# Fill products of a state-space stage in separate parts, and the dt rows held twice

## The diff under test

Each fill of TensorE is now issued in parts: XH and Z in two (one for each half of the contraction), CONV in four (one for each tap, the halo columns with the last), PROJ in four, the others in one. Each part has a tile of its own in the step, and only the last part signals. The order of the fills is changed (YT now follows DELTA, and DUT stands between the first and the other Z fills), and with it the tables of the three engines. The products with skips move from the second state of a step to the sixth. The weights of the dt rows stand in columns 0 to 15 and again in 96 to 111 of the projection, so that proj is 112 partitions high instead of 80, and wdt is loaded twice; the DELTA products use partitions 0 to 15 and 96 to 111 in turn, two of them issued one after the other. The store of y and the store of C are issued later in a step.

```diff
--- before.py
+++ after.py
 LN_EPS = 1e-5
 DI, DS, DC, R = 512, 16, 4, 16
 ND = DI // P
-X_DT, X_B, X_C = 0, 32, 64
-XPW = X_C + DS
+X_DT, X_B, X_C, X_DT2 = 0, 32, 64, 96
+XPW = X_DT2 + R
...
-                           [(xp_t[:, z, k, X_DT:X_DT + R], 0, R), (xp_t[:, z, k, X_B:X_B + DS], R, R + DS),
+                           [(xp_t[:, z, k, X_DT:X_DT + R], 0, R), (xp_t[:, z, k, X_DT2:X_DT2 + R], 0, R), (xp_t[:, z, k, X_B:X_B + DS], R, R + DS),
...
-        wdt = sb("wdt", [R, 2, DI], FP32)
+        wdt = sb("wdt", [XPW, 2, DI], FP32)
...
-        order = [(u, j) for u in range(STEPS + 2) for j in range(FILLS)
+        sequence = [*range(XH, YT), *range(PROJ, Z), *range(YT, PROJ), Z, *range(DUT, DUT + NTB), *range(Z + 1, DUT)]
+        order = [(u, j) for u in range(STEPS + 2) for j in sequence
                  if (2 <= u if YT <= j < PROJ else u < STEPS)]
...
-        PE_AT = {1: XH, 3: XH + 1, 5: XH + 2, 7: XH + 3,
-                 9: CONV, 12: CONV + 1, 15: CONV + 2, 18: CONV + 3,
-                 20: YT, 21: YT + 1, 23: YT + 2, 24: YT + 3,
-                 27: PROJ, 30: BT, 31: DELTA, 33: DELTA + 1, 40: DELTA + 2, 41: DELTA + 3,
-                 48: Z, 49: Z + 1, 51: Z + 2, 52: Z + 3,
-                 54: DUT, 55: DUT + 1, 57: DUT + 2, 58: DUT + 3}
+        parts = {j: KD if j < CONV or Z <= j < DUT else DC if j < YT else ND if j == PROJ else 1 for j in sequence}
+        PE_FROM = {0: XH, 2: XH + 1, 4: XH + 2, 6: XH + 3,
+                   8: CONV, 12: CONV + 1, 16: CONV + 2, 20: CONV + 3,
+                   28: PROJ, 33: BT, 34: DELTA, 40: DELTA + 2,
+                   44: YT, 45: YT + 1, 46: YT + 2, 47: YT + 3, 48: Z,
+                   50: DUT, 51: DUT + 1, 52: DUT + 2, 53: DUT + 3, 54: Z + 1, 56: Z + 2, 58: Z + 3}
+        PE_AT = {k + part: (j, part) for k, j in PE_FROM.items() for part in range(parts[j])}
+        SKIP_AT = 5
         SILU, SOFTPLUS = FILLS, FILLS + 1
         ACT_AT = {5: XH, 7: XH + 1, 9: XH + 2, 11: XH + 3,
-                  23: YT, 24: SILU, 25: YT + 1, 26: YT + 2, 28: YT + 3,
-                  31: PROJ, 34: BT, 38: SOFTPLUS, 46: SOFTPLUS + 1,
-                  52: Z, 53: Z + 1, 55: Z + 2, 56: Z + 3,
-                  57: DUT, 58: DUT + 1, 60: DUT + 2, 61: DUT + 3}
+                  27: SILU, 35: PROJ, 37: BT, 39: SOFTPLUS, 45: SOFTPLUS + 1,
+                  48: YT, 49: YT + 1, 50: YT + 2, 51: YT + 3, 53: Z,
+                  54: DUT, 55: DUT + 1, 56: DUT + 2, 57: DUT + 3, 59: Z + 1, 61: Z + 2, 63: Z + 3}
         JOIN = FILLS
-        DVE_AT = {11: CONV, 14: CONV + 1, 17: CONV + 2, 20: CONV + 3,
-                  32: DELTA, 33: DELTA + 1, 37: JOIN, 38: JOIN + 1,
-                  41: DELTA + 2, 42: DELTA + 3, 45: JOIN + 2, 46: JOIN + 3}
-        DU_AT = 46
+        DVE_AT = {11: CONV, 15: CONV + 1, 19: CONV + 2, 23: CONV + 3,
+                  34: DELTA, 35: DELTA + 1, 37: JOIN, 38: JOIN + 1,
+                  40: DELTA + 2, 41: DELTA + 3, 43: JOIN + 2, 44: JOIN + 3}
+        DU_AT = 44
         GATE_AT = 2
...
-                    sp.dma_start(wdt[:, z], dtw_scr[z]).then_inc(w_in, 16)
+                    for first in (X_DT, X_DT2):
+                        sp.dma_start(wdt[first:first + R, z], dtw_scr[z]).then_inc(w_in, 16)
...
-                        if h == 4 and s > 0:
-                            store_y(s - 1)
-                        if h == 4 and s + 1 < STEPS:
+                        if h == 6 and s + 1 < STEPS:
                             store_c(s + 1)
+                    if s > 0:
+                        store_y(s - 1)
                     if s == STEPS // 2 - 2:
...
-                def fill(s, j):
+                def fill(s, j, part):
 
                     z, b, p, c = where(s if s < STEPS else 0)
                     q, f = s % 2, number[s, j]
                     bank = ps_a[:, f % NA]
-                    if f >= NA:
+                    first, final = part == 0, part == parts[j] - 1
+                    if f >= NA and first:
                         evacuated(pe, f - NA)
                     if j < CONV:
-                        if j == XH:
+                        if j == XH and first:
                             pe.wait_ge(xn_in[q], 16 * (s // 2 + 1))
                             pe.wait_ge(win_in, 16 * 2 * (z + 1))
-                        for k in range(KD):
-                            last = nc.tensor.matmul(bank, win[:, k, j * P:(j + 1) * P], xn[:, q, k], start=k == 0, stop=k == KD - 1)
+                        last = nc.tensor.matmul(bank, win[:, part, j * P:(j + 1) * P], xn[:, q, part], start=first, stop=final)
                     elif Z <= j < DUT:
                         tb = j - Z
-                        for k in range(KD):
-                            last = nc.tensor.matmul(bank, xn[:, q, k, tb * P:(tb + 1) * P], win[:, k, DI:2 * DI], start=k == 0, stop=k == KD - 1)
+                        last = nc.tensor.matmul(bank, xn[:, q, part, tb * P:(tb + 1) * P], win[:, part, DI:2 * DI], start=first, stop=final)
                     elif YT <= j < PROJ:
                         dt = j - YT
                         if dt == 0:
@@ -1075,24 +1075,22 @@
                             last = nc.tensor.transpose(bank[:, tb * P:(tb + 1) * P], zs[:, q, tb, dt * P:(dt + 1) * P], ident[:, :])
                     elif j < YT:
                         dt = j - CONV
-                        if dt == 0:
+                        if dt == 0 and first:
                             pe.wait_ge(taps_ok, 2 * z + 1)
                             pe.wait_ge(taken, takes[s, XH + ND - 1])
-                        nc.tensor.matmul(bank, taps[:, z, dt, DC - 1], xh[:, dt], start=True, stop=False)
-                        for tap in range(DC - 1):
-                            back = DC - 1 - tap
-                            here, there = (slice(0, CH - back), slice(back, CH)) if z else (slice(back, CH), slice(0, CH - back))
-                            last = nc.tensor.matmul(bank[:, here], taps[:, z, dt, tap], xh[:, dt, there],
-                                                    start=False, stop=p == 0 and tap == DC - 2)
-                        for tap in range(DC - 1 if p else 0):
+                        back = part
+                        here, there = (slice(0, CH - back), slice(back, CH)) if z else (slice(back, CH), slice(0, CH - back))
+                        last = nc.tensor.matmul(bank[:, here], taps[:, z, dt, DC - 1 - back], xh[:, dt, there],
+                                                start=first, stop=final and p == 0)
+                        for tap in range(DC - 1 if p and final else 0):
                             back = DC - 1 - tap
                             here, there = (slice(CH - back, CH), slice(0, back)) if z else (slice(0, back), slice(DC - 1 - back, DC - 1))
                             last = nc.tensor.matmul(bank[:, here], taps[:, z, dt, tap], halo[:, dt, there],
                                                     start=False, stop=tap == DC - 2)
                     elif j == PROJ:
-                        pe.wait_ge(x_ok, s + 1)
-                        for k in range(ND):
-                            last = nc.tensor.matmul(bank[0:XPW], wxp[:, z, k], xc[:, q, k], start=k == 0, stop=k == ND - 1)
+                        if first:
+                            pe.wait_ge(x_ok, s + 1)
+                        last = nc.tensor.matmul(bank[0:XPW], wxp[:, z, part], xc[:, q, part], start=first, stop=final)
                     elif j == BT:
                         pe.wait_ge(taken, takes[s, PROJ])
                         for tb in range(NTB):
@@ -1100,14 +1098,16 @@
                                                        ident[X_B:X_B + DS, X_B:X_B + DS])
                     elif j < Z:
                         dt = j - DELTA
-                        last = nc.tensor.matmul(bank, wdt[:, z, dt * P:(dt + 1) * P], proj[X_DT:X_DT + R, q], start=True, stop=True)
+                        rows = slice(X_DT2, X_DT2 + R) if dt % 2 else slice(X_DT, X_DT + R)
+                        last = nc.tensor.matmul(bank, wdt[rows, z, dt * P:(dt + 1) * P], proj[rows, q], start=True, stop=True)
                     else:
                         tb = j - DUT
                         if tb == 0:
                             pe.wait_ge(du_ok, s + 1)
                         for dt in range(ND):
                             last = nc.tensor.transpose(bank[:, dt * P:(dt + 1) * P], du[:, dt, tb * P:(tb + 1) * P], ident[:, :])
-                    last.then_inc(filled, 1)
+                    if final:
+                        last.then_inc(filled, 1)
...
-                    if n == 1:
+                    if n == SKIP_AT:
                         for tb in range(NTB):
                             nc.tensor.matmul(ps_y[:, i, tb * P:(tb + 1) * P], xc[:, s % 2, i, tb * P:(tb + 1) * P], skips[:, where(s)[0], i],
                                              start=False, stop=False)
...
-                for j in range(FILLS):
```

(27 more changed lines are left out.)

## The computation

```python
xh, z = jnp.split(x @ in_w.T, 2, axis=-1)
xc = conv_b + sum((xp[:, k:k + L, :] * conv_w[:, k] for k in range(D_CONV)))   # xp: xh padded, D_CONV = 4
xc = jax.nn.silu(xc)
proj = xc @ xproj_w.T                                  # dt: 16 columns, Bm: 16, Cm: 16
delta = jax.nn.softplus(dt @ dt_w.T + dt_b)            # 512 channels
deltaA = jnp.exp(jnp.einsum('bld,dn->bldn', delta, A)) # 16 states for each channel
deltaBu = jnp.einsum('bld,bln->bldn', delta * xc, Bm)
h = dA * h + dBu;  y = jnp.einsum('bdn,bn->bd', h, c)  # the scan over the sequence
y = (ys + xc * D_param) * jax.nn.silu(z)
```

## The kernel as it stood

| | before |
|---|---|
| time, median of 3 runs | 4086.89 us |
| the profiled execution: time, span | 4088.45 us, 4086.5 us |
| mean granted clock of TensorE | 0.958 of full speed |
| busy over the span: PE, DVE, ACT, POOL | 90%, 72%, 68%, 35% |
| state-space stage | about 1,820 to 3,760 us |
| busy in it, 1940 to 2059 us (119 us): PE, DVE, ACT, POOL | 107.70, 88.53, 100.30, 85.31 us |

### One profiled run, no edit

One profiled execution on the slowest core, in us unless ns is written; L12 is line 12 of the kernel. 1 busy time (PEld: TensorE's weight loads), 2 busy tenths in 40 slices (PEclk: granted clock), 3 DMA queues, 4 the chain that ended last, 5 costly groups with the idle time before them and its releaser, 6 DMA issues. The chain is left out here.

```text
span 4086.5 us, 64166 instructions
## 1 busy us (share of the span) xinstructions
PE 3684.2 (90%) x20577; PEld 1992.2 (49%) x20577; DVE 2935.9 (72%) x3944; ACT 2759.7 (68%) x3830; POOL 1443.8 (35%) x1284
## 2 busy tenths in 40 slices
PE   7799999999999999658988889898888989887899
PEld 4223333233323332235666666666666666666454
DVE  5799999899989997144777777777777777777121
ACT  2256766667666667416888888788878888887232
POOL 3000000000000000003777666777766777777000
PEclk9789999999999999778999999999999999999899
DMA  5510100101010100140111111111111111112321
GB/s 141 142 34 3 41 18 26 32 12 40 4 40 4 40 4 4 64 138 32 43 53 53 48 47 53 42 63 53 53 42 53 53 42 53 48 48 64 114 77 61
DMA packets 121702, 202.32 MB, mean 50 GB/s; under 512 B 25392, under 2 KB 68368, under 8 KB 121456
## 3 DMA queue, kind: packets, MB, share of 16 engines
q1 hardware_dynamic: 101264, 173.97, 13.2%
q10 hardware_dynamic: 18656, 20.85, 1.7%
q0 software_dynamic: 1536, 4.20, 0.7%
HBM read 147.83 MB, written 50.72 MB: 49 GB/s over the span
## 5 line engine op out<-in xcount | busy, mean ns | idle before, releaser
L1047 POOL TENSOR_TENSOR m_g<-m_hs,m_cb 128x512 f32<-128x512 f32 x1024 | 1287.8, 1279 | 530.1 <-DVE m_hs L1323 519.6
L661 DVE TENSOR_REDUCE a_mx<-a_ps_m 128x1 f32<-128x512 f32 x2048 | 1311.1, 685 | 156.9 <-PE a_ps_m L520 139.3
L632 ACT ACTIVATE a_probs<-a_ps_s 128x1024 f32<-128x1024 f32 x1024 | 995.0, 1020 | 466.3 <-PE a_ps_s L557 465.7
L1323 DVE TENSOR_TENSOR_SCAN m_hs<-m_da,m_carry,m_ps_x 128x512 f32<-128x512 f32 x768 | 949.1, 1268 | 332.1 <-PE m_ps_x L1120 326.7
L1249 ACT ACTIVATE m_da<-m_delta,m_a_cur 128x512 f32<-128x512 f32 x1024 | 731.7, 715 | 182.5 <-DVE m_hs L1323 181.6
L520 PE MATMUL a_ps_m<-a_k,a_q 112*128 112x512 bf16 x2048 | 732.0, 394 | 41.6 <-DMA a_q<-q_scr 26.3
L1120 PE MATMUL m_ps_x<-m_ident,m_bu 128*128 128x128 f32 x4096 | 646.6, 282 | 98.6 <-DVE m_hs L1323 77.9
L1234 ACT ACTIVATE m_bu<-m_dut,m_bt 128x512 f32<-128x512 f32 x1024 | 730.0, 713 | 2.3 <-PE m_ps_x L1120 2.1
L1132 PE MATMUL m_ps_y<-m_ident,m_g 128*128 128x128 f32 x4096 | 629.5, 277 | 14.4 <-POOL m_g L1047 14.1
L1120 PEld LDWEIGHTS m_ps_x<-m_ident,m_bu 128*128 128x128 f32 x4096 | 477.4, 145 | 299.0 <-issue 212.4
L557 PE MATMUL a_ps_s<-a_q,a_k 115*128 115x512 bf16 (+1 forms) x2048 | 611.3, 381 | 1.4
(11 more groups left out here) (156 smaller groups left out, 2559.3 us busy)
## 6 DMA issues: line engine op xcount, KB each, us to landing
m_cb<-c_scr SPq DMA_DIRECT2D x128, 512.0 KB, 3.6
y_scr<-m_ysb SPq DMA_DIRECT2D x16, 1024.0 KB, 4.2
ffn_y<-y_scr SPq DMA_DIRECT2D x16, 1024.0 KB, 10.2
a_k<-k_scr SPq DMA_DIRECT2D x224, 64.0 KB, 2.2
a_q<-q_scr SPq DMA_DIRECT2D x224, 64.0 KB, 2.6
m_xn<-xn_scr SPq DMA_DIRECT2D x16, 512.0 KB, 4.9
q_scr<-p_partsq SPq DMA_DIRECT2D x24, 256.0 KB, 2.4
k_scr<-p_partsk SPq DMA_DIRECT2D x24, 256.0 KB
```

The costliest lines, as they stand in the source:

```text
L632: nc.scalar.activation(probs[:, t % 2, 2 * half:2 * half + 2], ps_s[half][:, :, :], ACT.Exp, scale=float(DK) ** -0.5).then_inc(exped, 1)
L661: nc.vector.reduce_max(mx[:, i // NC, i % NC:i % NC + 1], bank(i), AX.X).then_inc(m_maxed, 1)
L1047: nc.gpsimd.tensor_tensor(g[:, t % NG], hs[:, t % NHS], cb[:, quarter % 2, n % CQ], ALU.mult).then_inc(g_ok, 1)
L1323: nc.vector.tensor_tensor_scan(hs[:, t % NHS, rev], da[:, t % NDA, rev], ps_x[:, t % NX, rev], carry[:, n, i:i + 1] if p else 0.0, ALU.mul ...
```

## Measured

New time over old: 0.9681, so faster.

The changed kernel takes 3956.95 us, the median of 4 runs (3951.41 to 3962.69), against 4087.41 us for the kernel before in the same session: a ratio of 0.9681, with a 95% interval of 0.9664 to 0.9698, or 130 us less.

A forecast was written before the change was run, and what follows sets the result against it. TensorE was taken to bound each step up to PROJ (51 us), ScalarE the rest (57 to 59): 108 to 110 us, near 10 less. Over fifteen steps, about 150 us less gave 3,938 us, range 3,885 to 4,020.

The forecast's parts named there:

- the part of a step from its first product (XH) to PROJ: First part of each state-space step: bound by TensorE, 51 us for 28 tiles, against 60.2 us for 26 before.
- the rest of a step: From PROJ to the step's end: bound by ScalarE, estimated at 57 to 59 us for 36 tiles, 59 for 38 before.
- the wait of the first DELTA pair for ScalarE: After PROJ: BT and the first two DELTA products wait for ScalarE's copies; no separate size given.
- fifteen steps: Fifteen of the sixteen state-space steps prepare a next one and gain near 10 us each, about 150 us in all.
- The step that failed: State-space stage: a whole CONV fill, near 4 us, outlasts VectorE's two injected tiles (2.5 us), so each one starves VectorE.
- The sum: TensorE's work before PROJ: 28 x 0.88, 24 parts x 0.86, four halos x 0.58, four skip products x 0.88, making 51 us.
- The dt rows held twice: DELTA products in each step: doubling these rows adds no columns and is worth at most some 1 us a step.
- The way to the other side: Fills close before ScalarE's late slots: late copies stop injects, 11 us more a step, about 4,105 us; slower had chance 0.06.

## Looking back

### Why the prediction was right, and in one step wrong

The state-space stage has 16 steps, each of 64 tiles with one scan of VectorE in each. YT is what TensorE does to turn the finished y (four transposes, each into one of two banks that ScalarE must then copy out), PROJ the projection, SILU two long activations of ScalarE with a table load on each side of them, and CONV, DELTA and Z are the other products made between the scans for the next step.

The main cause of the 130 us is that TensorE, which bounds the first 28 tiles of each step, no longer stands there behind ScalarE. Before, in the step read, it was idle 4.48 us at a YT transpose whose bank ScalarE emptied only after its SILU work, and then ran over 4 us at a granted clock of 0.50; with short idles, and on the mean of 14 steps, 8.4 us of the 64.5 for these tiles were not work. After, 50.9 us of work take 50.3, and a step takes 110.6 us instead of 119.8. With YT alone put back between CONV and PROJ in the changed kernel, an idle of 4.78 us is back, the first 28 tiles take 6.6 us more, and the time is 4077.05 us, against 3956.95 with YT behind DELTA and 4087.41 before. Not all of these 120 us are the stop behind SILU: in the later tiles, which YT had left, TensorE then stood 2.13 us at an add that waits for GpSimd, in place of 0.67, and these tiles got no shorter.

The gain needs more than that one thing, and the parts don't add up singly. Fills in parts in the old order and tables took 4088.02 us: no gain, as TensorE only came earlier to the same stop and stood 6.56 us there. YT moved alone in the old tables took 4093.09 us: the stop went, and new waits came, for the banks that VectorE empties with its last step on the DELTA fills (JOIN). The new order and tables with whole fills took 4014.19 us, or 4022.14 with each fill at the tile of its first part: 65 to 73 us gained. Only on top of them are the parts worth something, 57 to 65 us. Which entries of the new tables the gain needs was not separated.

Point by point:

- That TensorE bounds the part of a step from its first product (XH) to PROJ, and that it would take 51 us for 28 tiles, was right: 51.3 us were measured in one step, against 60.2 for 26 tiles before.
- That the rest of a step is bound by ScalarE and takes 57 to 59 us for 36 tiles was right in its mechanism and 1 to 2 us short: 59.6 us in one step, 60.3 as a mean. ScalarE was busy 57.45 us of the 59.6 and idle 1.62 and 0.48 us, both in front of SOFTPLUS, where it waits for VectorE's copies of DELTA. The prediction named the wait of the first DELTA pair for ScalarE but gave it no size: the pair took 2.24 us, since its second product waits for ScalarE's copy of BT, and it held up the inject (the transposes that feed a scan) that VectorE's scan ahead of the second of these copies waited for, 0.99 us. What the half clock behind the pair (a granted clock of 0.50 from 2502.70 to 2505.20 us) added was not separated. So a step came to 110.6 us where 108 to 110 was said, and 9.2 us were saved, from a step of 119.8 and not 119, where near 10 was said.
- That fifteen steps would gain was one too many: the first prepares a next one, but has no YT, and kept its time (113.8 us before, 113.7 after). It is no clean test of YT, though: its first 28 tiles became 6.6 us shorter, of which 3.4 are PROJ's move to later tiles, and the other 36 became 6.5 us longer, with TensorE standing 2.26 us at the add that waits for GpSimd. 14 x 9.2 = 129 us; the smaller saving and the missing step are, to 2 us, the 19 us between 3,938 and 3,957.
- The step that failed was the reason given first for the saving: that each whole CONV fill starves VectorE, and so costs. VectorE's waits of 29 us a step stood for the price, but in the first 28 tiles VectorE is not the bound. TensorE has 16 us of CONV to do in any case; while it does them VectorE must wait, at length or in small pieces. After the change it still waits 138.8 us in 1000, before 247.9. What bursts do cost is 0.7 us for each CONV, measured on whole fills in the new order (8.2 us from one CONV to the next for 7.5 us of work), when TensorE waits afterwards for VectorE to catch up. In parts alone, with order and tables as before, they gained nothing.
- The sum held all the same because it was made from TensorE's work and not from VectorE's waits. In it, the 60.2 us already had the stop and the half clock inside, and the 51 had neither. That YT "no longer queues behind the long SILU work of ScalarE" stood in half a sentence of the prediction, and was most of the matter; that the number came out owes something to luck. The prediction also missed the other direction of the same tie: ScalarE, too, stood 3.72 us at its YT copy, with SILU behind it.
- The dt rows held twice were put at no more than 1 us a step: 0.85 us, in one of the two pairs; with all products on one row group the kernel took 3964.82 us.
- The way to the other side, that late copies of ScalarE would stop the injects for 11 us a step, did not come about: in the changed kernel TensorE was never idle for such a copy longer than 0.7 us from 2300 to 3300 us. The 11 us were worked out from no row. With YT moved alone in the old tables the gain was used up in the late tiles, but by waits for VectorE, of 2.15 and 1.26 us in the step read.

Two places of the Trainium skill bear on this. "TensorE: Matmul & The Clock Gate", part 1 ("What's actually happening"), gives the array's clock two states, 1.2 and 2.4 GHz, the lower one after idleness. The trace agrees for this stop, with 0.50 after the idle of 4.48 us and four transposes at 0.85 us in place of 0.44. The same page, part 3 ("Packing small matmuls — row/col tiling"), says that matmuls with a small contraction can be placed on different tiles of the array and then run at the same time. The trace agrees, with 1.13 us for a pair of DELTA products on two groups of rows and 1.98 us on one.

### What to carry to other kernels

Ask first which engine bounds the stretch, and count only its time that is not work; the waits of the engines behind it are no measure of what can be gained. In an in-order pipeline with two banks, look for a fill whose bank is emptied by an engine behind its own longest task, and put there work that needs nothing from that engine. Here splitting long pieces paid only once the long stop was gone; before, it only brought the bounding engine sooner to the stop. And look at what a moved piece meets in its new place: one slot for YT met banks that were still full and gave the whole gain back, another filled a wait for GpSimd.

### What the runs showed of the hardware

With YT moved alone in the old tables, a stop of 2.15 us of TensorE was already followed by rows at half speed (1.06 us for the row of four transposes in place of 0.60), and so was the first DELTA pair of the changed kernel, though the longest idle of TensorE in the 10 us ahead of it was 0.60 us. So the half clock cannot be laid to one long idle each time; what the chip counts was not tested.

Switching ScalarE's tables cost no more than the load itself: in the changed kernel the second load starts at 2486.24 us, 0.02 us after the end of SILU, and the next activation at 2487.53, 1.29 us for the switch. In "ScalarE: Activation LUTs", section "What ACT_TABLE_LOAD costs", the Trainium skill gives 1283 ns for the load and adds about 1380 ns of drain to each switch; the load agrees, the drain is not seen in these rows, and the measurement decides.
